# Moving the masks' loads, the experts' loads and two elementwise jobs in a four-layer conditional kernel

## The diff under test

SyncE issues six masks ahead of the write of `wr_blocks` and all others ahead of the first `values_out`. `values_out(1)` comes right behind `values_back(0)`, then all of experts 0 to 7; `values_out(2)` and experts 8 to 15 come ahead of `values_back(2)`. For units 1 and 2 the values go out as whole rows of `blkp`, keys included (2 MB in 16 KB rows, where it was about 0.9 MB in 512-byte pieces). VectorE scales the probabilities of all pairs (before only of the last one), and GpSimd adds the identity to the experts. GpSimd's third patch waits for the first patch, not for the first `values_out`.

```diff
-            for b in range(2 * MB):
+            for b in range(6):
+                load_mask(b)
             for kv in range(2):
                 sp.wait_ge(s_perm[NU, kv], 1)
             sp.dma_start(wr_blocks, blkw[0:NWI, :]).then_inc(s_base, 16)
+            for b in range(6, B):
                 load_mask(b)
...
+                if u == 0:
+                    sp.dma_start(v_rows[0:PU[u]], by_o[u][0:PU[u], :, 1, :]).then_inc(s_vo[u], 16)
+                else:
+                    sp.dma_start(kv_rows[u - 1], blkp[u][:, :]).then_inc(s_vo[u], 16)
...
             values_out(0)
-            for b in range(2 * MB, 2 * MB + 4):
-                load_mask(b)
             values_back(0)
-            for b in range(4):
+            values_out(1)
+            for b in range(8):
                 expert(b)
-            values_out(1)
-            for b in range(2 * MB + 4, 3 * MB):
-                load_mask(b)
             values_back(1)
-            for b in range(4, 8):
-                expert(b)
             values_out(2)
-            for b in range(3 * MB, B):
-                load_mask(b)
-            values_back(2)
             for b in range(8, NE):
                 expert(b)
+            values_back(2)
...
-            pool.wait_ge(s_vo[0], 16)
+            pool.wait_ge(s_patch[0], 16)
             patch(2)
...
-            for p in range(PAIRS - 1):
-                pool.wait_ge(s_ri, p + 1)
-                pool.tensor_tensor(e_, e_, ri[...], ALU.mult).then_inc(s_pn, 1)
+            for g in range(NT):
+                pool.wait_ge(s_we[g % B4], 16 * B4 * (g // B4 + 1))
+                for kc in range(KC):
+                    w_ = We4(g)[:, :, kc, kc * P:(kc + 1) * P]
+                    ptt(w_, w_, ident.unsqueeze(1).broadcast_to([P, B4, P]), ALU.add).then_inc(s_wx, 1)
...
-                    if p == PAIRS - 1:
-                        dve.wait_ge(s_pn, PAIRS - 1)
-                        tt(e_, e_, ri[...], ALU.mult).then_inc(s_pn, 1)
+                    dve.wait_ge(s_ri, n)
+                    tt(e_, e_, ri[...], ALU.mult).then_inc(s_pn, 1)
...
-                g = group_at(n, ADD_X)
-                if g is not None:
-                    dve.wait_ge(s_we[g % B4], 16 * B4 * (g // B4 + 1))
-                    for kc in range(KC):
-                        tt(w_, w_, ident..., ALU.add).then_inc(s_wx, 1)
```

More of the change, by code:

```diff
@@ L116, in program @@
         wr_blocks = wr_rows.rearrange("(p o) c -> p (o c)", o=BLOCK)
-        v_rows = nc.dram_tensor("v_rows", [NU, P, BLOCK, KV], F32).ap()
+        v_rows = nc.dram_tensor("v_rows", [P, BLOCK, KV], F32).ap()
+        kv_rows = nc.dram_tensor("kv_rows", [NU - 1, P, BLOCK * 2 * KV], F32).ap()
         mask_rows = nc.dram_tensor("mask_rows", [P, KEYS + LAST], BF16).ap()
@@ L326, in program @@
         Q_STEP = {0: (2, 1), 1: (2, 2), 2: (2, 3), 3: (3, 1), 4: (3, 2), 5: (3, 3)}
-        BIAS_STEP = 2
         L1_BANK = (5, 6)
         TURN, PV, PROJECT, LAYER3 = 1, 2, 4, 4
-        ADD_X, KEEP_O, KEEP_X3, RESULT = 3, 4, 5, 6
+        KEEP_O, KEEP_X3, RESULT = 4, 5, 6
         group_at = lambda n, lag: (n - lag) // 2 if n >= lag and (n - lag) % 2 == 0 and (n - lag) // 2 < NT else None
@@ L395, in values_out @@
                 sp.wait_ge(s_patch[u], 16)
-                sp.dma_start(v_rows[u, 0:PU[u]], by_o[u][0:PU[u], :, 1, :]).then_inc(s_vo[u], 16)
+                if u == 0:
+                    sp.dma_start(v_rows[0:PU[u]], by_o[u][0:PU[u], :, 1, :]).then_inc(s_vo[u], 16)
+                else:
+                    sp.dma_start(kv_rows[u - 1], blkp[u][:, :]).then_inc(s_vo[u], 16)
             def values_back(u):
@@ L404, in values_back @@
                 b0, b1 = SEQS[0] * u, SEQS[0] * u + SEQS[u]
-                src = v_rows[u, 0:PU[u]].rearrange("(b j) o c -> (j o) b c", j=WB)
+                if u == 0:
+                    src = v_rows[0:PU[u]].rearrange("(b j) o c -> (j o) b c", j=WB)
+                else:
+                    src = kv_rows[u - 1][0:PU[u], :].rearrange("(b j) (o k c) -> (j o) b k c", j=WB, o=BLOCK, k=2)[:, :, 1, :]
                 for i in range(2):
@@ L533, in _ @@
             pool.wait_ge(s_l1, 4)
-            for p in range(PAIRS - 1):
-                pool.wait_ge(s_ri, p + 1)
[L536 to L543, removed]
+            for g in range(NT):
[3 more added lines that the diff above has]
+                    ptt(w_, w_, ident.unsqueeze(1).broadcast_to([P, B4, P]), ALU.add).then_inc(s_wx, 1)
+                pool.indirect_dma_start(out=be[g], out_offset=None, in_=b3,
+                                        in_offset=bass.IndirectOffsetOnAxis(ap=eid_i[:, g:g + 1], axis=0)).then_inc(s_be[g], 16)
         @block.scalar
@@ L945, in _ @@
                     dve.reciprocal(ri[:, p % 2, :], rs[:, p % 2, :]).then_inc(s_ri, 1)
-                    if p == PAIRS - 1:
-                        dve.wait_ge(s_ri, PAIRS)
-                        dve.wait_ge(s_pn, PAIRS - 1)
-                        e_ = pr[:, p % 2, :, :].rearrange("p u r -> p (u r)").rearrange("p (i r) -> p i r", i=4)
-                        tt(e_, e_, ri[:, p % 2, :].unsqueeze(2).broadcast_to([P, 4, KEYS]), ALU.mult).then_inc(s_pn, 1)
+                    dve.wait_ge(s_ri, n)
+                    e_ = pr[:, p % 2, :, :].rearrange("p u r -> p (u r)").rearrange("p (i r) -> p i r", i=4)
+                    tt(e_, e_, ri[:, p % 2, :].unsqueeze(2).broadcast_to([P, 4, KEYS]), ALU.mult).then_inc(s_pn, 1)
                 g = group_at(n, RESULT)
@@ L968, in _ @@
                     q_part[i][piece]()
-                g = group_at(n, ADD_X)
-                if g is not None:
-                    dve.wait_ge(s_we[g % B4], 16 * B4 * (g // B4 + 1))
-                    for kc in range(KC):
-                        w_ = We4(g)[:, :, kc, kc * P:(kc + 1) * P]
-                        tt(w_, w_, ident.unsqueeze(1).broadcast_to([P, B4, P]), ALU.add).then_inc(s_wx, 1)
         @block.tensor
```

## The program it belongs to

```python
x = x + einsum('bct,bcd->bdt', x, W0[cond])                   # 0: mixes the tokens
x = x + x @ W1.T + ((x @ A[ad].T) @ Bm[ad].T) * s[ad]         # 1: adapter
# 2: attention over paged blocks, window 128, 8 heads on 4 KV heads
q, k, v = rope(rms(x @ Wq.T)), rope(rms(x @ Wk.T)), x @ Wv.T
k_blocks, v_blocks = scatter of k and v at positions kv_lens + t, through the block table
p = softmax(where(allowed, q k_all^T * 256**-0.5, -inf))
x = x + (p @ v_all) @ Wo.T
x = x + einsum('bsi,bio->bso', x, W3[id]) + b3[id]            # 3: one of 16 experts
```

## Baseline

| | before |
|---|---|
| median of 3 runs | 160.92 us (160.25 to 162.71) |
| profiled execution, and its span | 162.41 us, 160.6 us |
| TensorE matmul busy | 119.0 us (74%) |
| VectorE busy | 97.1 us (60%) |
| GpSimd busy | 63.4 us (39%) |
| DMA moved | 34.19 MB, mean 213 GB/s |

### One profiled run, no edit

One profiled execution on the slowest core, in us unless ns is written; L12 is line 12 of the kernel. 1 busy time (PEld: TensorE's weight loads), 2 busy tenths in 40 slices (PEclk: granted clock), 3 DMA queues, 4 the chain that ended last, 5 costly groups with the idle time before them and its releaser, 6 DMA issues.

```text
span 160.6 us, 4138 instructions
## 1 busy us (share of the span) xinstructions
PE 119.0 (74%) x1418; PEld 92.3 (57%) x1418; DVE 97.1 (60%) x318; ACT 80.1 (50%) x233; POOL 63.4 (39%) x65
## 2 busy tenths in 40 slices
PE   7669999989989486683599820497006999999762
PEld 7558858888465176462478520295005777867641
DVE  0599868477998822599519900740018769899361
ACT  3124295665233639977159720436004567888300
POOL 6677605704784500053605610262004756454000
PEclk9956999999999999789569995569755599999999
DMA  3985999989983374649875588733987888862100
GB/s 102 223 268 156 348 422 365 292 314 402 389 268 124 92 241 141 174 107 293 249 243 146 158 234 224 215 75 86 270 267 218 242 248 266 271 183 97 37 33 33
DMA packets 34333, 34.19 MB, mean 213 GB/s; under 512 B 9482, under 2 KB 32398, under 8 KB 33055
## 3 DMA queue, kind: packets, MB, share of 16 engines
q1 hardware_dynamic: 31369, 20.57, 45.7%
q0 software_dynamic: 2528, 12.82, 21.7%
q10 hardware_dynamic: 416, 0.56, 1.1%
HBM read 31.39 MB, written 6.64 MB: 237 GB/s over the span
## 4 chain that ended last, share of the span: by engine, by line
SPq 25%; PE 25%; DMA 17%; issue 13%; DVE 9%; POOL 4%; ACT 3%; another core or an unknown queue 2%; POOLq 1%; DVEq 0%
DMA v_rows<-blkp 7%; SPq L370 6%; SPq L369 5%; DMA blkp<-wr_rows,patch_i 4%; SPq L410 4%; POOL wr_rows L514 3%; SPq L389 3%; PE bank L1137 3%; SPq L390 3%; PE bank L1148 3%; PE bank L996 3%; DMA lens_i<-in_itok_B 3%; SPq L409 2%; PE bank L1003 2%; PE bank L1163 2%
## 5 line engine op out<-in xcount | busy, mean ns | idle before, releaser
L537 POOL TENSOR_TENSOR xin_m<-xin_m,ri 128x704 f32<-128x704 f32 x15 | 22.0, 1465 | 45.7 <-DVE ri L945 45.6
L689 ACT ACTIVATE xin_m<-kvn_m,nb 128x176 f32<-128x176 f32 x64 | 27.5, 438 | 18.2 <-DVE nb L932 18.2
L1083 PE MATMUL bank<-kt_m,natQ 32*64 32x176 f32 x256 | 15.6, 365 | 22.3 <-DVE nb L932 20.6
L975 DVE TENSOR_TENSOR blkp<-blkp,cst 128x512 f32<-128x512 f32 x16 | 14.9, 971 | 27.1 <-DMA blkp<-in_L_cond_W 27.1
L1083 PEld LDWEIGHTS bank<-kt_m,natQ 32*64 32x64 f32 x256 | 9.6, 153 | 26.5 <-issue 25.6
L932 DVE CUSTOM_DVE_ANT_0 kvn_m<-bank,mask_m 128x176 f32<-128x176 f32 x64 | 18.0, 336 | 7.7 <-PE bank L1083 6.3
L699 ACT COPY x_m<-bank 128x512 f32<-128x512 f32 x16 | 9.4, 585 | 15.0 <-PE bank L1095 12.5
L514 POOL DMA_INDIRECT wr_rows<-kvn_m,row_i x8 | 10.6, 1321 | 8.0 <-DVEq L888 5.9
L689 ACT ACTIVATION_READ_ACCUMULATOR xin_m<-kvn_m,nb 128x1 f32 x64 | 12.4, 194 | 0.0
L1095 PE MATMUL bank<-cst,xin_m 128*128 128x128 f32 x64 | 11.4, 307 | 0.7 <-POOL xin_m L537 0.7
L1137 PE MATMUL bank<-w_m,WoT 128*128 128x128 f32 x64 | 11.0, 324 | 1.0 <-DVE w_m L964 0.9
(11 more groups left out here) (194 smaller groups left out, 267.2 us busy)
## 6 DMA issues: line engine op xcount, KB each, us to landing
blkp<-in_L_cond_W SPq DMA_DIRECT2D x32, 256.0 KB, 3.6
v_rows<-blkp SPq DMA_DIRECT2D x2, 968.0 KB
wr_rows<-blkp SPq DMA_DIRECT2D x1, 1536.0 KB, 8.2
mask_m<-mask_rows SPq DMA_DIRECT2D x32, 44.0 KB
vm_m<-v_rows SPq DMA_DIRECT2D x4, 320.0 KB, 3.9
xin_m<-in_x SPq DMA_DIRECT2D x2, 512.0 KB
out<-wq_m SPq DMA_DIRECT2D x8, 128.0 KB, 2.5
v_rows<-blkp SPq DMA_DIRECT2D x1, 880.0 KB
```

What stands on the lines that cost most here:

```text
L537: pool.tensor_tensor(e_, e_, ri[:, p % 2, :].unsqueeze(2).broadcast_to([P, 4, KEYS]), ALU.mult).then_inc(s_pn, 1)
L689: act.activation(pr_seq(n % 2, u, j), S[:, n % 2, u, j, :], ACT.Exp, bias=nb[:, n % 2, 2 * u + j:2 * u + j + 1], scale=-1.0, accum_out=rs[ ...
L975: tt(w_, w_, ident.unsqueeze(1).broadcast_to([P, B4, P]), ALU.add).then_inc(s_wx, 1)
L1083: i_ = mm(bank[2 + (2 * p + u) % 3][GS * T * k:GS * T * k + GS * T, j * KEYS:(j + 1) * KEYS], QT[h, b // B4, b % B4, :], KT[h, b, :], star ...
```

## Forecast, written ahead of the run

The prediction took the loop from about 78 to 121 us to be bound by the experts' arrival. Its sum was 160.9 us less about 13 to 16, near 146 us, range 138 to 153.

## Timing with the edit

The kernel now needs 4.7% less time.

| | before | after |
|---|---|---|
| median of 3 runs | 160.92 us | 153.39 us (152.66 to 155.48) |
| ratio to before | 1 | 0.953 (95%: 0.940 to 0.966) |
| profiled execution, and its span | 162.41, 160.6 us | 155.48, 153.7 us |
| VectorE waiting for experts | 27.1 us | 0 |
| TensorE busy, granted clock | 119.0 us, 0.872 | 122.8 us, 0.899 |

What follows compares the result with a forecast made beforehand.

Steps and rivals of the forecast that it cites:

- the experts' arrival bounded the middle of the kernel: About 78 to 121 us: the loop is bound by the experts' arrival; VectorE waited 27.1 us ahead of the identity adds.
- 107 had been forecast: Arrival of the third group of four experts: near 107 us instead of 120 us.
- the doubled stores would cost little: Two value stores carry twice the bytes, some 2 MB more, counted within the 8 MB to move before expert 11.
- 8 MB at somewhat above the mean of 213 GB/s: DMA from the store near 75 us to expert 11: some 8 MB must move, putting the third group near 107 us.
- the masks in SyncE's list: Experts are late behind value transfers and masks, four masks taking 6.67 us; the last sixteen masks leave this list.
- From there the kernel before needed 39 us to its end: From the third group's wait on: the kernel before took 39 us to its end (121.3 to 160.6 us).
- The swap of jobs is nearly even on VectorE: VectorE's loop: a scaling per pair replaces two adds of 971 ns per two pairs, nearly even.
- VectorE no longer stands still while an expert is late: Identity adds moved to GpSimd: VectorE no longer waits for late experts; no size of its own given.
- 13 to 16: Total saving in us taken from 160.9 us, giving near 146 us.
- the 1.1 of the estimate: GpSimd's identity adds: estimated at 1.1 us each, from 1465 ns for 704 columns, and said to fit easily.
- The way to the other side: Doubled stores fill the DMA queue, early masks delay writers' blocks, layer 3 waits on TensorE: 165 us; slower 0.03.

## Looking back

### Why the prediction was wrong

The main cause of the measured gain is the new order of transfers: alone, with the engines' jobs as they had been, it takes the kernel to 0.899 of its time (146.7 us beside 163.1). The main cause of the miss is the exchange of jobs. Alone it gains about 1% (162.4 beside 163.1), but on top of the new order it costs some 5 points, so that the whole change stands at 0.953, and at 0.951 when it was run again. The forecast had put it at nothing.

- **Right: the experts' arrival bounded the middle of the kernel.** VectorE stood 27.1 us for experts before. With the new order the third group of four landed by 104.5 us instead of 120.0 (107 had been forecast), and the ninth step of the loop began at 106.9 us in one trace and 109.0 in the other, instead of 121.2.
- **Right, by another way: the doubled stores would cost little.** They were reckoned as part of 8 MB at somewhat above the mean of 213 GB/s. From 75 us to the third group's arrival at 104.5 us the DMA moved 10.3 MB at 349 GB/s, more bytes than assumed and at a higher rate.
- **Misread: the masks in SyncE's list.** They were said to hold up the experts, by the example of four masks (6.67 us) behind the second value store. But SyncE had to wait for that store in any case: it landed at 89.37 us, 1.2 us after the last of these masks was issued. The masks behind the first and the third store do end right ahead of the values' return and may have held it up; but in the changed kernel, with no masks in between, the first return began at 73.25 us and not at 69.50. The third return, with experts 8 to 15 behind it, in SyncE's list before:

```profile
100.31 10.33 SPq L370 DMA_DIRECT2D mask_m<-mask_rows  x8
110.69 0.45 SPq L409 DMA_DIRECT2D vm_m<-v_rows  x1
...
113.61 8.35 SPq L390 DMA_DIRECT2D blkp<-in_L_cond_W  x8
```

In the changed kernel these experts stand ahead of that return and are issued from 91.8 us. How much of the gain is due to the masks is not shown.

- **Wrong: "From there the kernel before needed 39 us to its end", taken over as it stood.** From the ninth step to the end the changed kernel took 46.8 us in one trace and 41.0 in another; with the old jobs and the new order it took 38.2. The difference per step is larger than 41.0 against 39 looks: the kernel before ran its first two pairs there in 8.4 us, at a granted clock of 0.61 behind its wait, and the others in 6.1 to 6.3 us; the changed kernel took 7.1 to 7.2 us for each two pairs at full clock.
- **Wrong: "The swap of jobs is nearly even on VectorE".** In busy time it is (97.1 and 94.2 us). But a busy sum does not say where in an engine's order the work stands. VectorE's scaling, 0.89 us at the least, came to stand ahead of two things that TensorE's projection waits for: the addition that empties its bank and the copy of the attention output. GpSimd had done the scaling beside them. With both put ahead of the scaling (and the biases fetched ahead), two pairs took 6.2 to 7.0 us instead of 7.1 to 7.6, and the ratio fell from 0.918 to 0.902. Putting only the copy ahead left TensorE waiting 9.1 us, where it had been 10.7: the wait had passed to the addition.
- **Overlooked: the bias fetch.** It hung in GpSimd's loop behind the scalings: the first was issued at 78.1 us and used at 103.1. In the new loop it hangs behind an add that waits for experts. The first was issued at 91.4 us and landed 8.5 us later, beside a DMA that moved 392 GB/s (before, these fetches took 2.9 to 5.3 us), and VectorE stood 3.2 us for it (5.2 in the other trace), TensorE 3.8 us (6.3). With all biases fetched ahead, the ratio was 0.918 instead of 0.951. Moved in this order, the biases are 3.3 of the 5 points and the place of the scaling 1.6; as each ratio is known to about one point to either side, which of the two is larger is not shown.
- **"VectorE no longer stands still while an expert is late" held, and was worth little.** With the exchange alone, TensorE stood 11.6 us at layer 3 for the same late experts. Both engines work in order and depend on each other in every step, so the wait only moved. With the new order alone VectorE still waited 10.4 us for experts, and the ninth step came at 107.1 us, about as early as without those waits.
- **That the new order alone came near the forecast is partly luck.** The forecast, 146 us, is 0.907 of 160.9; the new order alone came to 0.899. But 107 plus 39 us leaves out the 1.3 us of the add between them and ends at the span, 1.8 us short of the time (160.6 and 162.41 us); in that kernel the third group came 1.1 us sooner than reckoned and the rest took 1.1 us less, which makes up for most of it. No row gives the 16 us of "13 to 16". GpSimd's adds took 1.28 us each, not the 1.1 of the estimate.
- The way to the other side did not come. The DMA did fill (336 GB/s from 75 to 110 us), but the third group was early all the same, the write of the writers' blocks took 7.5 us (8.2 before), and TensorE waited 2.0 us for GpSimd's adds. What the single moves within the new order (masks, whole rows, experts, third patch) are worth was not taken apart.

### What to carry to other kernels

When a job passes from one in-order engine to another, compare not busy times but what stands behind it in the new queue and who waits for that; here two short operations behind a scaling of at least 0.89 us stretched two pairs from 6.3 to over 7 us. Take along everything that was tied to the old loop: a fetch that had run ahead of need became late as it was put behind a waiting add. And when a move removes a wait, ask which engine meets the same late data next; only issuing the data earlier brought the second half of the loop forward.

### What the runs showed of the hardware

**TensorE's clock.** After its longest wait for VectorE, TensorE went on at a lower clock. In the second trace of the changed kernel, 150.0 us long, it stood 6.29 us up to 101.7 us. The windows around it give length, busy time and count of TensorE, its weight loads, VectorE, ScalarE and GpSimd, then TensorE's granted clock, DMA share and rate:

```profile
93.40:101.60 8.20, 2.05 (x54) 1.47 (x53) 2.84 (x12) 2.56 (x10) 2.18 (x3) 0.74 1.02 389
101.60:109.00 7.40, 7.26 (x83) 5.70 (x84) 2.53 (x12) 2.93 (x11) 4.17 (x4) 0.60 1.12 306
109.00:116.20 7.20, 6.27 (x136) 4.76 (x134) 5.32 (x23) 5.36 (x21) 3.00 (x3) 1.00 0.90 260
```

The granted clock was 0.60 right after the wait, part of the stretch at 1.2 instead of 2.4 GHz: projection's eight matmuls took 2.08 us instead of 1.16. The Trainium skill, page "TensorE: Matmul & The Clock Gate", section "Part 1: The HAM clock gate", says that the throttled state is the default and activity lifts it; the trace agrees, with 0.60 behind the idle stretch and 1.00 after 7.26 us of work in 7.40.

This was not new: the kernel before had the same behind its wait for the third group of experts.

```profile
121.20:129.60 8.40, 7.66 (x96) 5.89 (x97) 5.83 (x24) 4.36 (x18) 5.31 (x4) 0.61 0.85 231
```

In the first trace of the changed kernel, 153.7 us long, the clock also fell later, where waits were short:

```profile
114.60:118.30 3.70, 2.01 (x54) 1.43 (x52) 3.63 (x13) 2.56 (x10) 2.43 (x2) 1.00 0.82 224
118.30:125.00 6.70, 6.57 (x99) 5.07 (x103) 2.52 (x12) 2.63 (x11) 4.70 (x5) 0.75 0.81 246
125.00:128.30 3.30, 1.27 (x48) 0.81 (x36) 3.25 (x12) 2.49 (x10) 2.42 (x2) 1.00 0.16 52
128.30:134.30 6.00, 5.86 (x81) 4.39 (x82) 2.58 (x13) 2.56 (x10) 1.34 (x2) 0.72 0.56 180
```

Four pairs took 19.7 us (114.6 to 134.3) instead of the 14.3 that the second trace has for them (116.2 to 130.5); that is most of the difference between the two traces from the ninth step to the end (46.8 and 41.0 us). TensorE was busy for 2.01 of 3.70 us and 1.27 of 3.30 us ahead of the two falls. Why it fell in one execution and not in the other stays open.

**VectorE beside GpSimd.** The scaling took 0.89 us alone and 1.81 us at 115.89 us, while GpSimd's identity adds ran (2.79 us from 115.87). The Trainium skill, page "GPSIMD Engine Reference", section "1. Specifications", says that GpSimd's SBUF interfaces are shared with VectorE and contend with VectorE's instructions of two SBUF inputs; the trace agrees.

**Whole rows.** The 2 MB store in 16 KB rows landed in 10.3 us (median of two); a 968 KB store in 512-byte pieces took 10.5 us before, by the chain of waits (78.91 to 89.37 us), and another 12.9 us after (60.3 to 73.2 us). Twice the bytes took no longer. The stores also differ in the partitions they take (128 and 121), so that the size of the pieces alone is not shown to be the reason.
